# A perceiver block on one core: the self attention's values are spread by 16 transfers inside SBUF, its tokens are loaded once, and the experts' row loads are reordered

**Trace summary.** One profiled execution on the slowest core, in us unless ns is written; L12 is line 12 of the kernel. 1 busy time (PEld: TensorE's weight loads), 2 busy tenths in 40 slices (PEclk: granted clock), 3 DMA queues, 4 the chain that ended last, 5 costly groups with the idle time before them and its releaser, 6 DMA issues. The chain is left out here.

```text
span 1696.6 us, 43189 instructions
## 1 busy us (share of the span) xinstructions
PE 1642.0 (97%) x13974; PEld 1431.6 (84%) x13974; DVE 1112.1 (66%) x2446; ACT 999.4 (59%) x2549; POOL 911.5 (54%) x1074
## 2 busy tenths in 40 slices
PE   7999999999999999999999999999999899896998
PEld 6888888888889898888888888888887788783987
DVE  6776767676677766766767766767665687772222
ACT  5656666666666665656565666666665677661221
POOL 6827364554637282828282736454554477764233
PEclk9999999999999999999999999999999999998999
DMA  5414232332314141415151324233331467664592
GB/s 194 117 55 114 64 99 73 86 86 72 103 55 111 47 121 37 134 30 136 27 131 53 107 66 106 60 98 82 89 97 38 133 185 216 203 178 131 190 338 73
DMA packets 128537, 183.82 MB, mean 108 GB/s; under 512 B 29960, under 2 KB 77836, under 8 KB 128080
## 3 DMA queue, kind: packets, MB, share of 16 engines
q1 hardware_dynamic: 123376, 170.06, 35.1%
q0 software_dynamic: 4480, 12.14, 1.9%
q10 hardware_dynamic: 608, 0.66, 0.1%
HBM read 147.31 MB, written 37.04 MB: 109 GB/s over the span
## 5 line engine op out<-in xcount | busy, mean ns | idle before, releaser
L391 POOL TENSOR_TENSOR prob<-prob,rinv 128x512 f32<-128x512 f32 x224 | 229.5, 1045 | 451.8 <-DVE rinv L622 451.7
L738 PE MATMUL s_bank<-ct,qu 128*128 128x258 f32 x3072 | 424.5, 287 | 3.9 <-ACT prob L495 1.9
L738 PEld LDWEIGHTS s_bank<-ct,qu 128*128 128x128 f32 x3072 | 391.4, 189 | 25.2 <-ACT prob L495 12.5
L738 PE MATMUL u_bank<-pt,cs 128*128 128x512 f32 x1536 | 378.6, 395 | 0.2 <-ACT pt L463 0.2
L495 ACT ACTIVATE prob<-s_bank,negmax 128x257 f32<-128x257 f32 x512 | 241.4, 474 | 223.6 <-DVE negmax L618 213.7
L738 PEld LDWEIGHTS u_bank<-pt,cs 128*128 128x128 f32 x1536 | 279.8, 188 | 58.4 <-ACT pt L463 0.5
L618 DVE TENSOR_REDUCE negmax<-s_bank 128x1 f32<-128x257 f32 x512 | 205.3, 418 | 80.0 <-PE s_bank L738 80.0
L614 DVE TENSOR_SCALAR u<-u_bank,c_last_group 128x512 f32<-128x512 f32 x128 | 96.2, 751 | 181.8 <-ACT u L484 181.8
L484 ACT ACTIVATE u<-u_bank,c_last_group 128x512 f32<-128x512 f32 x128 | 88.1, 688 | 149.6 <-PE u_bank L738 149.6
L384 POOL TENSOR_TENSOR cs<-craw,cs 128x512 fp32r<-128x512 f32 x128 | 170.5, 1332 | 10.3
L594 DVE TENSOR_TENSOR pt<-pt_bank,pt 128x512 fp32r<-128x512 f32 x256 | 172.5, 679 | 0.1
(11 more groups left out here) (198 smaller groups left out, 2581.7 us busy)
## 6 DMA issues: line engine op xcount, KB each, us to landing
ct_raw<-in_ctx_t SPq DMA_DIRECT2D x128, 258.0 KB, 2.7
craw<-in_ctx SPq DMA_DIRECT2D x128, 256.0 KB, 3.6
w_expert<-in_w_ffn SPq DMA_DIRECT2D x32, 768.0 KB, 7.2
clast<-in_ctx SPq DMA_DIRECT2D x128, 128.0 KB, 3.7
buf_d<-empty_rows SPq DMA_DIRECT2D x16, 642.5 KB, 6.2
rows<-buf_d SPq DMA_DIRECT2D x32, 257.0 KB, 3.2
v_d<-v_sb SPq DMA_DIRECT2D x16, 272.0 KB, 6.9
v_bd<-v_d SPq DMA_DIRECT2D x64, 68.0 KB
```

Of the source, the lines that this page charges most:

```text
L391: pool.tensor_tensor(half, half, rinv[:, b % 2, :].unsqueeze(2).broadcast_to([P, RT, P]), ALU.mult).then_inc(p_scaled, 1)
L738: mm = pe.matmul(out, w, m, start=first and i == 0, stop=last and i == len(terms) - 1)
```

**Old kernel.**

| | us |
|---|---|
| time, median of 3 | 1698.85 |
| profiled execution | 1698.43 |
| its span | 1696.6 |
| TensorE busy | 1642.0 (97%) |
| VectorE busy | 1112.1 |
| ScalarE busy | 999.4 |
| GpSimd busy | 911.5 |
| DMA, mean over the span | 108 GB/s |

**Task.**

```python
# x: (128, 32, 256) after the cross attention
n = layernorm(x)                                  # 16 heads of 16
q, k, v = heads(n @ Wq + bq), heads(n @ Wk + bk), heads(n @ Wv + bv)
attn = softmax(q @ k.T / 4 + alibi_bias)          # 32 x 32, per batch and head
x = x + concat(attn @ v) @ Wf + bf
xt = x.reshape(4096, 256)                          # experts: top-1, 160 slots each
probs = softmax(xt @ w_router); top1 = argmax(probs)
buf[e, slot] = xt                                  # accepted tokens of expert e
y = (silu(buf @ w_gate) * (buf @ w_up)) @ w_down   # per expert
out = xt + where(accepted, y * gate, 0)
```

**Patch.** In the self attention the store of the values in HBM and the four reads are replaced by 16 transfers straight from `v_sb` to `v_bd`, one for each of four batch positions and four heads. The tokens are loaded once, into four buffers instead of two; GpSimd adds the bias in place once the first normalization has read them, and the residual reads them there. An expert's weights go in three transfers of 256 KB, at three places of the round: before the spread, after it, and after the store of `out`; the same three pieces are used for the later experts. At the experts SyncE waits, before it loads the rows of expert 2, until the first third rows have landed.

```diff
--- before.py
+++ after.py
@@ -47,6 +47,8 @@
 EP = 64
 
 NW, EG = 16, 4
+
+XB = 4
 EPS = 1e-5
 PASSES = ((0, 0), (0, 1), (1, 0))
 
@@ -925,7 +927,7 @@
         half = sb("minus_half2", [P, KC, 1])
         minus = sb("minus_one2", [P, KC, 1])
         eps = sb("epsilon2", [P, KC, 1])
-        xb = sb("x1_plus_bias", [P, 2, KC, D])
+        x1_more = sb("x1_more", [P, XB - 2, KC, D])
 
         k_bd = sb("k_bd", [P, KC, HR, GT])
         v_sb = sb("v_sb", [P, 2, KC, HR, HR * HV])
@@ -972,8 +974,6 @@
 
         set_pool, v_ones, bf_full, bf_ok = (sem(n) for n in ("set_pool", "v_ones", "bf_full", "bf_ok"))
         bv_ok = sem("bv_wide_ok")
-        xb_in = [sem(f"xb_in{s}") for s in range(2)]
-        v_stored = sem("v_stored")
         v_in = [sem(f"v_in{s}") for s in range(2)]
         z_out = [sem(f"z_out{s}") for s in range(RB)]
         aggr2_ok, var2_ok, rstd2_ok, shift2_ok, xn2_ok = (sem(f"ln2_{n}") for n in ("aggr", "var", "rstd", "shift", "xn"))
@@ -993,8 +993,10 @@
 
         x1_rows = scratch["x1"].rearrange("(g c p) d -> g p c d", c=KC, p=P)
         out_rows = out.rearrange("(g b) s d -> g (b s) d", g=G).rearrange("g (c p) d -> g p c d", p=P)
-        v_stored_rows = scratch["v"].rearrange("s (t p) n -> s p t n", p=P)
-        v_heads = scratch["v"].rearrange("s (b k) (h n) -> s h k b n", k=SQ, h=HR)
+
+        def tokens(i):
+            s = i % XB
+            return x1[:, s] if s < 2 else x1_more[:, s - 2]
 
         def batches_of(t):
             return [(t * HR + b, slice(b * SQ, (b + 1) * SQ)) for b in range(HR)]
@@ -1002,47 +1004,45 @@
         @block.sync
         def _(sp):
             def load_x1(i):
-                if i >= 2:
-                    sp.wait_ge(xn_ok, i - 1)
+                if i >= XB:
+                    sp.wait_ge(x2_ok, i - XB + 1)
                 if i == G - 1:
                     sp.wait_ge(x_out, G * 16)
-                sp.dma_start(x1[:, i % 2], x1_rows[i]).then_inc(x_in[i % 2], 16)
-
-            def load_xb(i):
-                if i >= 2:
-                    sp.wait_ge(x2_ok, i - 1)
-                sp.dma_start(xb[:, i % 2], x1_rows[i]).then_inc(xb_in[i % 2], 16)
+                sp.dma_start(tokens(i), x1_rows[i]).then_inc(x_in[i % XB], 16)
 
             def spread_v(i):
                 s = i % 2
                 sp.wait_ge(v_ok, i + 1)
                 if i >= 2:
-                    sp.wait_ge(v_in[s], i // 2 * 16 * HR)
-                sp.dma_start(v_stored_rows[s], v_sb[:, s].rearrange("p t h n -> p t (h n)")).then_inc(v_stored, 16)
-                sp.wait_ge(v_stored, (i + 1) * 16)
-                if i >= 2:
                     sp.wait_ge(o_full, (i - 1) * KC)
                 else:
                     sp.wait_ge(set_pool, 7 + 2 * i)
-                for h in range(HR):
-                    sp.dma_start(v_bd[h * SQ:(h + 1) * SQ, s, :, h, :], v_heads[s, h]).then_inc(v_in[s], 16)
+
+                for b in range(HR):
+                    for h in range(HR):
+                        sp.dma_start(v_bd[h * SQ:(h + 1) * SQ, s, b:GB:HR, h, :], v_sb[b * SQ:(b + 1) * SQ, s, :, h, :]).then_inc(v_in[s], 16)
 
             def store_z(i):
                 sp.wait_ge(z_ok, i * 2 + 2)
                 sp.dma_start(out_rows[i], row[:, i % RB, :, D:2 * D]).then_inc(z_out[i % RB], 16)
 
             for r in range(-1, G + 1):
-                if 2 <= r + 3 < G:
+                if r == -1:
+                    load_x1(2)
+                    load_x1(3)
+                if XB <= r + 3 < G:
                     load_x1(r + 3)
-                if 0 <= r + 1 < G:
-                    load_xb(r + 1)
                 if 0 <= r < NW:
                     sp.wait_ge(pt_ok, (r + 1) * KC)
-                    load_experts(nc.sync, ins, w_expert, we_in, r)
+                    load_experts(nc.sync, ins, w_expert, we_in, r, 0)
                 if 0 <= r + 1 < G:
                     spread_v(r + 1)
+                if 0 <= r < NW:
+                    load_experts(nc.sync, ins, w_expert, we_in, r, 1)
                 if 0 <= r - 1 < G:
                     store_z(r - 1)
+                if 0 <= r < NW:
+                    load_experts(nc.sync, ins, w_expert, we_in, r, 2)
             for s in range(RB):
                 sp.wait_ge(z_out[s], len(range(s, G, RB)) * 16)
 
@@ -1071,10 +1071,11 @@
                 pool.tensor_tensor(shift2[:, :, :], mv2[:, :, 0:1], rstd2[:, :, :], ALU.mult).then_inc(shift2_ok, 1)
 
             def add_bias(i):
-                pool.wait_ge(xb_in[i % 2], (i // 2 + 1) * 16)
+
+                pool.wait_ge(xn_ok, i + 1)
                 if i == 0:
                     pool.wait_ge(bf_ok, 1)
-                pool.tensor_tensor(xb[:, i % 2], xb[:, i % 2], bf[:, :].unsqueeze(1).broadcast_to([P, KC, D]), ALU.add).then_inc(xb_ok, 1)
+                pool.tensor_tensor(tokens(i), tokens(i), bf[:, :].unsqueeze(1).broadcast_to([P, KC, D]), ALU.add).then_inc(xb_ok, 1)
 
             def subtract(i, j):
                 pool.wait_ge(max_ok, i * 2 + j + 1)
@@ -1150,7 +1151,7 @@
                 if i:
                     act.wait_ge(xt_full, i)
                 for c in range(KC):
-                    op = nc.scalar.activation(xn[:, c, :], x1[:, i % 2, c, :], ACT.Identity, scale=rstd[:, c, :], bias=shift[:, c, :])
+                    op = nc.scalar.activation(xn[:, c, :], tokens(i)[:, c, :], ACT.Identity, scale=rstd[:, c, :], bias=shift[:, c, :])
                 op.then_inc(xn_ok, 1)
 
             def copy_xt(i):
@@ -1180,7 +1181,7 @@
             def copy_v(i):
                 act.wait_ge(v_full, i + 1)
                 if i >= 2:
-                    act.wait_ge(v_stored, (i - 1) * 16)
+                    act.wait_ge(v_in[i % 2], i // 2 * 16 * HR * HR)
                 nc.scalar.activation(v_sb[:, i % 2].rearrange("p t h (g n) -> p (t h g) n", n=HV)[:, :, 0:HD],
                                      v_b[:, :].rearrange("p (a n) -> p a n", n=HD), ACT.Copy).then_inc(v_ok, 1)
 
@@ -1259,11 +1260,11 @@
         @block.vector
         def _(dve):
             def stats_1(i):
-                dve.wait_ge(x_in[i % 2], (i // 2 + 1) * 16)
+                dve.wait_ge(x_in[i % XB], (i // XB + 1) * 16)
                 if i:
                     dve.wait_ge(shift_ok, i)
                 for c in range(KC):
-                    dve.bn_stats(stats[:, c, :], x1[:, i % 2, c, :])
+                    dve.bn_stats(stats[:, c, :], tokens(i)[:, c, :])
                 dve.drain()
                 for c in range(KC):
                     op = dve.bn_aggr(mv[:, c, :], stats[:, c, :])
@@ -1311,7 +1312,7 @@
                 if i:
                     dve.wait_ge(z_ok, i * 2)
                     dve.wait_ge(shift2_ok, i)
-                dve.tensor_tensor(x2[:, :, :], f_b[:, :].rearrange("p (t d) -> p t d", t=KC), xb[:, i % 2], ALU.add).then_inc(x2_ok, 1)
+                dve.tensor_tensor(x2[:, :, :], f_b[:, :].rearrange("p (t d) -> p t d", t=KC), tokens(i), ALU.add).then_inc(x2_ok, 1)
                 dve.wait_ge(x2_ok, i + 1)
                 for c in range(KC):
                     dve.bn_stats(stats2[:, c, :], x2[:, c, :])
@@ -1478,7 +1479,7 @@
                 mm.then_inc(pt_full, 1)
 
             def mix(i, t):
-                pe.wait_ge(v_in[i % 2], (i // 2 + 1) * 16 * HR)
+                pe.wait_ge(v_in[i % 2], (i // 2 + 1) * 16 * HR * HR)
                 pe.wait_ge(pt_ok, i * KC + t + 1)
                 if t == 0 and i:
                     pe.wait_ge(x2_ok, i)
@@ -1576,9 +1577,9 @@
             keep_busy(pe, q_b, ident, 8)
 
 
-def load_experts(engine, ins, w_expert, we_in, e):
-
-    engine.dma_start(w_expert[:, e % NW].rearrange("p w c n -> p (w c n)"), ins["w_ffn"][e].rearrange("p w c n -> p (w c n)")
+def load_experts(engine, ins, w_expert, we_in, e, n):
+
+    engine.dma_start(w_expert[:, e % NW, n].rearrange("p c n -> p (c n)"), ins["w_ffn"][e][:, n].rearrange("p c n -> p (c n)")
                      ).then_inc(we_in[e // EG % (NW // EG)], 16)
 
 
@@ -1640,6 +1641,9 @@
                 sp.dma_start(rows[:, e % NR, :], buf[e, 0:P, :]).then_inc(r_in[e % NR], 16)
 
             for e in range(EXPERTS):
+                if e == 2:
+
+                    sp.wait_ge(t_in[0], 16 * EG)
                 load_rows(e)
                 if e % EG == 0 and e:
                     load_rest(e // EG)
@@ -1647,7 +1651,8 @@
                 if e % EG == 2 and NW // EG <= i < GROUPS:
                     sp.wait_ge(y_full, rest_of(i - NW // EG) + 1)
                     for k in range(EG):
-                        load_experts(nc.sync, ins, w, w_in, i * EG + k)
+                        for n in range(3):
+                            load_experts(nc.sync, ins, w, w_in, i * EG + k, n)
 
         @block.gpsimd
         def _(pool):
@@ -1745,7 +1750,7 @@
 
             def gate_up(e):
                 i, s = e // EG, e % NB2
-                pe.wait_ge(w_in[i % (NW // EG)], 16 * EG * (e // NW + 1))
+                pe.wait_ge(w_in[i % (NW // EG)], 16 * 3 * EG * (e // NW + 1))
```

(5 more changed lines are left out.)

**Predicted.** The prediction took TensorE to set the pace of the self attention's rounds. It summed 7 us from waits for the spread and 2 us at the experts to 9 us saved, forecasting 1690 us, between 1680 and 1702.

**Outcome.** Run time went up by 1.2%.

The kernel with the change takes 1721.28 us (median; 1719.67 to 1721.68) against 1699.87 us before (1695.19 to 1703.72): a ratio of 1.0125, 95% interval 1.0098 to 1.0152. It is slower by 1.25%, about 21 us.

The account below looks back on a forecast made before the run.

Parts of the forecast that it names:

- The price of an issue: Self attention, SyncE: each transfer of the spread takes 0.45 us to issue (1.81 us for four), so 16 take 7.2 us.
- When the values are there: Self attention: 7.2 us of issue and 2.2 us of landing, values there after 9.4 us, about 2.5 us sooner.
- The 12.0 us: Self attention, kernel before: time from the start of the values' store until the spread has landed.
- falling by 7: Self attention: TensorE's seven waits for the spread, 11.1 us in all, shrink by about 7 us.
- Room on SyncE: Self attention: SyncE's list grows from 9 to 21 transfers, 9.5 us of issue, and still fits a 12.35 us round.
- its strongest way to the other side: Self attention: SBUF-to-SBUF issues cost 0.6 us or more, 21 take 12.6 us, SyncE sets the round: 1712 us; slower by over 0.5%: 0.12.
- The parts that were put down as lying off the path: The token load that goes away and the weights in three pieces only ease the queue; no term in the sum.
- The third rows: Start of the experts: third rows no longer share engines with rows two to five, giving back about 2 of 3.2 us.

**Why the forecast of a faster kernel was wrong.**

The main cause: the 16 transfers cost SyncE far more time to issue than they save in waiting. One spread takes 11.6 us to issue (mean of the 16 spreads in the trace after), and with five other transfers SyncE is busy for the whole round, 14.4 us, where TensorE goes at 12.9 us when it waits for nothing. With the values sent through HBM again, and all else of the change kept, the kernel took 1686.92 us instead of 1721.28: this part costs 34.4 us, the others win about 12.6 us of it back.

1. *The price of an issue.* The forecast took 0.45 us for each of the 16 transfers, from a row of four reads from HBM. Measured are a median of 0.597 us and, with the slow ones and the gaps, 0.72 us (11.6 us for 16). This is the term that was mis-sized, and most of the rest hangs on it. A kernel with 16 reads from HBM of the same shape had a median of 0.427 us, so the price of one kind of transfer was carried over to another. Half the bytes in each of 16 transfers left it at 0.591 us, and the kernel at 1717.22 us; 8 transfers of full size took 6.0 us a round, and the kernel 1686.2 us. (That run left out half of the values; a kernel that computes everything would need them moved in another way.)

2. *When the values are there.* The forecast had them after 9.4 us (7.2 of issue, 2.2 of landing), 2.5 us sooner than before. It is 11.6 + 1.7 = 13.3 us, later and not sooner. The landing was near (1.7 us on the mean of 13 waits, against 2.2), the issue was not. The 12.0 us that it took for the kernel before came from one slow round: the mean of the 16 spreads there is 6.7 us from the store to the first read and 1.98 us for the four reads, with 2.2 us of landing 10.9 us. So even at 0.45 us an issue the gain would have been about 1.5 us a spread. TensorE wants the values 11.2 us after the copy, as the kernel with the store put back shows, so the wait for them rose from 11.1 to 34.3 us instead of falling by 7.

3. *Room on SyncE.* The forecast counted 21 transfers at 0.45 us as 9.5 us in a round of 12.35 us. They take 14.4 us and the round is as long. SyncE waited 1.5 us in 205 us. The forecast named this as its strongest way to the other side, with 0.6 us an issue and 1712 us; the price it set there was nearly that of the median, and the time came out 9 us higher.

4. *Two bounds, not one.* Taking two transfers a round away from SyncE (the weights in one piece) gave 2.5 us, hardly beyond the spread of the executions, instead of some 15, though SyncE then waited 20.8 us for work. Taking all the weights out of the rounds gave 13.62 us a round instead of 14.43, with 19.0 us of waits for the spread left. A spread's own chain, 12.5 us and more from the copy to the landing, where 11.2 us are to be had, holds the round up even where the queue has room. To be as fast as the kernel with the store, the spread would have to be shorter, not only the list.

5. *The clock.* The forecast counted waits at their own length. After a wait of 4.73 us the granted clock was 0.50, and 64 matmuls took 1.74 us in place of 1.16 us. Waits of 3.2 us left it at 1.00 twice, so what a wait adds can't be read from its length. Over the whole kernel TensorE was busy 7.0 us longer with the same 13974 matmuls (1649.0 against 1642.0 us), which is an estimate of what the lower clock cost beyond what it cost before. With the weights in one transfer the mean clock over 205 us was 0.93, against 0.96; no run shows how much of SyncE's freed time was lost that way.

6. *The parts that were put down as lying off the path.* They are worth about 12.6 us (ratio 0.9927, interval 0.9905 to 0.9949, with the values through HBM). The weights in three pieces and the tokens loaded once leave less in the queue ahead of the store: in one round it was back in 3.35 us instead of 7.2, SyncE's wait for it fell from 97.4 us to 50.3, and TensorE's wait for the spread from 11.1 to 0.8. The forecast had seen that this wait could be cleared, and gave the credit to the wrong part. All of the gain comes before the experts, so the order of the row loads there has no share in it. How the two other parts share it was not tried, and not all of it is the store's wait: of the 9.9 us between the profiled executions, 6.0 us lie in one round of the kernel before, where TensorE stopped for 4.35 us without a cause in the profile.

7. *The third rows.* The forecast had 2 us back from the wait before the experts' first third rows. That wait did fall, from 3.2 to 1.4 us, but TensorE's waits for the rows themselves are 1.8 us against 1.2, and the stage from the first row load to the end took 134.1 us against 134.5: at most 0.4 us won. With the values through HBM again it took 134.5 us, with a wait for the third rows of 1.2 us. Shortening that wait did not shorten the stage.

Not settled: why some issues out of SBUF take up to 2.4 us, why the source makes an issue dearer (one trace of reads from HBM shows that it does), and what stops TensorE for 4.35 us in the kernel before.

**What to carry to other kernels.**

In these runs a transfer cost its queue an issue whatever it carried, and an exchange of few transfers for many must be priced from transfers of the same kind, source and destination included. Ask two things of a list of transfers on one queue: does the whole list fit in a round, and does the chain from the data's readiness through the last issue to the landing fit in the time until they are wanted; here both failed, and mending the first alone gave little. Where a store is slow to come back, look first at what stands ahead of it in the queue: splitting and dropping those transfers cleared nearly all of TensorE's wait for the values (0.8 us left of 11.1), which the change meant to clear by dropping the store.

**What the runs showed of the hardware.**

An issue on SyncE's queue had a median of 0.597 us from SBUF to SBUF and 0.427 us from HBM to SBUF, for the same shape of 64 runs of 272 bytes, and 0.591 us for 32 runs out of SBUF. The Trainium skill, "DMA: Bandwidth & Descriptors", section "Anatomy of one DMA — SWDGE (gpsimd) path", says that many descriptors can be emitted before their incremental cost shows up; it says so of the other path, and on this one the trace agrees, with 6 ns between 32 and 64 runs. The same section puts the sequencer's dispatch at some 50 ns; that too is said of the other path, and what an issue holds up SyncE for in these traces is about ten times as long.
